# Edge gathers that read their indices in place, and 125-row transfers made as 112 and 13 rows, in a four-layer graph network

### Which function is being tuned?

```python
# layer 0, applied twice (4 heads of 64)
h = (x @ W).reshape(n, HEADS, HID)
e = leaky_relu(a_s[src] + a_d[dst], 0.2)
ex = exp(e - segment_max(e, dst)[dst])
alpha = ex / segment_sum(ex, dst)[dst]
out = segment_sum(h[src] * alpha, dst) + b

# layer 1
proj = x @ W2.T
out = relu(x @ W1.T + segment_sum(proj[src], dst))

# layer 2 (1 head, LeakyReLU 0.01, edge attributes in the score)
a = leaky_relu(sum((h[src] + e) * attn, -1), 0.01)
out = relu(segment_sum(h[src] * softmax_over_dst(a), dst))

# layer 3, applied twice (32 heads of 8): keys and messages gathered by src
# each layer then: x = x + out + mix(layernorm(x)); x = x + experts(layernorm(x))
```

### Which lines change?

Layers 0 and 2 no longer use the loop with a run-time counter for their gathers: the program writes out all 52 chunks, and each gather reads its column of indices from `e_src` directly. The copies and the tile `ix` are gone there; layer 3 keeps them. Layer 1 does the same with its 104 groups. The second part makes each transfer of 125 rows (stores of tables, of expert inputs and of the output, loads of kept rows, and the first load of x) as two transfers, of 112 and of 13 rows, and doubles the counts that are waited for.

```diff
+PA = 112
 ...
-        ix = ph.sb("ix", [128, 2 * NB, CT], I32)
+        ix = ph.sb("ix", [128, 2 * NB, CT], I32) if kind == "hgt" else None
 ...
-            piped(gp, NCH, [(0, indices), (1, gather)], 2 * NB)
+            if kind == "hgt":
+                piped(gp, NCH, [(0, indices), (1, gather)], 2 * NB)
+            else:
+                for k in range(NCH):
+                    if k >= NB:
+                        gp.wait_ge(s_out, CT * (k - NB + 1))
+                    for j in range(CT):
+                        gp.indirect_dma_start(g[:, k % NB, j, 0:W], None, table,
+                                              bass.IndirectOffsetOnAxis(ap=idx[:, k * CT + j:k * CT + j + 1].bitcast(U32), axis=0)).then_inc(s_g[k % NB], 16)
 ...
-                    sp.dma_start(to, rows_out).then_inc(s_stored[b], 16)
+                    sp.dma_start(to[0:PA], rows_out[0:PA]).then_inc(s_stored[b], 16)
+                    sp.dma_start(to[PA:P], rows_out[PA:P]).then_inc(s_stored[b], 16)
 ...
-                    sp.dma_start(out[P * t:P * t + P, :], x[:, t, :]).then_inc(s_out, 16)
+                    sp.dma_start(out[P * t:P * t + PA, :], x[0:PA, t, :]).then_inc(s_out, 16)
+                    sp.dma_start(out[P * t + PA:P * t + P, :], x[PA:P, t, :]).then_inc(s_out, 16)
 ...
-            def indices(i, b):
-                if later(i, RB):
+            for i in range(NG):
+                if i >= RB:
                     gp.wait_ge(s_out, EG * (i - RB + 1))
-                gp.tensor_copy(ix[:, b, :], core.e_src[:, bass.ds(i * EG, EG)]).then_inc(s_ix, 1)
-
-            def gather(i, b):
-                gp.wait_ge(s_ix, i + 1)
-                gp.nop(nofuse=True)
                 for j in range(EG):
-                    gp.indirect_dma_start(g[:, b, j, :], None, table,
-                                          bass.IndirectOffsetOnAxis(ap=ix[:, b, j:j + 1].bitcast(U32), axis=0)).then_inc(s_g[b], 16)
-            piped(gp, NG, [(1, gather), (0, indices)], 8)
+                    gp.indirect_dma_start(g[:, i % RB, j, :], None, table,
+                                          bass.IndirectOffsetOnAxis(ap=core.e_src[:, i * EG + j:i * EG + j + 1].bitcast(U32), axis=0)).then_inc(s_g[i % RB], 16)
```

More of the change, by code:

```diff
@@ L1267, in take @@
                 if mode == "pass" and later(t, 4):
-                    v.wait_ge(s_stored[b], 4 * (t - b) if not isinstance(t, int) else 16 * (t // 4))
+                    v.wait_ge(s_stored[b], 8 * (t - b) if not isinstance(t, int) else 32 * (t // 4))
                 if mode == "copy" and bias is None:
@@ L1296, in store @@
                         rows_out, to = dst[:, bass.ds(t, 1), 0:table.shape[1]].rearrange("p o c -> p (o c)"), table[bass.ds(t * P, P), :]
-                    sp.dma_start(to, rows_out).then_inc(s_stored[b], 16)
+                    sp.dma_start(to[0:PA], rows_out[0:PA]).then_inc(s_stored[b], 16)
+                    sp.dma_start(to[PA:P], rows_out[PA:P]).then_inc(s_stored[b], 16)
                 each(sp, NT, store, 4)
                 for b in range(4):
-                    sp.wait_ge(s_stored[b], 16 * ((NT - b + 3) // 4))
+                    sp.wait_ge(s_stored[b], 32 * ((NT - b + 3) // 4))
 def weights(core, ph, name, M, *srcs):
@@ L1782, in _ @@
                         sp.wait_ge(s_x, t - 3)
-                    sp.dma_start(back[:, t % 4, :], part["back"][P * t:P * t + P, :]).then_inc(s_back[t % 4], 16)
+                    sp.dma_start(back[0:PA, t % 4, :], part["back"][P * t:P * t + PA, :]).then_inc(s_back[t % 4], 16)
+                    sp.dma_start(back[PA:P, t % 4, :], part["back"][P * t + PA:P * t + P, :]).then_inc(s_back[t % 4], 16)
                 if t < NT and out is not None:
                     sp.wait_ge(s_x, t + 1)
-                    sp.dma_start(out[P * t:P * t + P, :], x[:, t, :]).then_inc(s_out, 16)
+                    sp.dma_start(out[P * t:P * t + PA, :], x[0:PA, t, :]).then_inc(s_out, 16)
+                    sp.dma_start(out[P * t + PA:P * t + P, :], x[PA:P, t, :]).then_inc(s_out, 16)
                 if t < NT and keep is not None:
                     sp.wait_ge(s_xn, t + 1)
-                    sp.dma_start(keep[0][P * t:P * t + P, :], xn[:, t, :]).then_inc(keep[1], 16)
+                    sp.dma_start(keep[0][P * t:P * t + PA, :], xn[0:PA, t, :]).then_inc(keep[1], 16)
+                    sp.dma_start(keep[0][P * t + PA:P * t + P, :], xn[PA:P, t, :]).then_inc(keep[1], 16)
                 t = i - 5
@@ L1794, in _ @@
                         sp.wait_ge(s_half, t + 1)
-                    sp.dma_start(table[P * t:P * t + P, :], rows[:, t % 4, :] if passing else dst[:, t, 0:table.shape[1]]).then_inc(s_store[t % 4], 16)
+                    made = rows[:, t % 4, :] if passing else dst[:, t, 0:table.shape[1]]
+                    sp.dma_start(table[P * t:P * t + PA, :], made[0:PA]).then_inc(s_store[t % 4], 16)
+                    sp.dma_start(table[P * t + PA:P * t + P, :], made[PA:P]).then_inc(s_store[t % 4], 16)
             if table is not None:
                 for b in range(4):
-                    sp.wait_ge(s_store[b], 16 * ((NT - b + 3) // 4))
+                    sp.wait_ge(s_store[b], 32 * ((NT - b + 3) // 4))
             if out is not None:
-                sp.wait_ge(s_out, 16 * NT)
+                sp.wait_ge(s_out, 32 * NT)
         if fetch:
@@ L1882, in _ @@
                     if t >= 4:
-                        act.wait_ge(s_store[t % 4], 16 * (t // 4))
+                        act.wait_ge(s_store[t % 4], 32 * (t // 4))
                     act.copy(rows[:, t % 4, 512:passing], out1[:, t % B1, 1, 0:passing - 512]).then_inc(s_half, 1)
@@ L1966, in _ @@
                         if back is not None:
-                            v.wait_ge(s_back[t % 4], 16 * (t // 4 + 1))
+                            v.wait_ge(s_back[t % 4], 32 * (t // 4 + 1))
                             v.drain()
@@ L1999, in _ @@
                         if t >= 4:
-                            v.wait_ge(s_store[t % 4], 16 * (t // 4))
+                            v.wait_ge(s_store[t % 4], 32 * (t // 4))
                         v.tensor_copy(rows[:, t % 4, 0:min(passing, 512)], out1[:, t % B1, 0, 0:min(passing, 512)])
@@ L2267, in gather @@
                                           ).then_inc(s_x[b], 16)
-                gp.wait_ge(s_tx, 16 * NT)
+                gp.wait_ge(s_tx, 32 * NT)
                 for t in range(TT):
@@ L2382, in _ @@
                         v.tensor_reduce(w[i][:, :, D + 4 * k:D + 4 * k + 4], tmp[:, i, k, :, :].rearrange("p k (h c) -> p k h c", h=4), AX.X, ALU.add)
-                v.wait_ge(s_first, 16)
+                v.wait_ge(s_first, 32)
                 v.drain()
@@ L2447, in layer1 @@
         RB = 8
-        ix = pe_.sb("ix", [128, 8, EG], I32)
         g = pe_.sb("g", [128, RB, EG, D])
@@ L2462, in layer1 @@
         side = pe_.psum("side", [128, 4, 512])
-        s_ix, s_here, s_out, s_added = (pe_.sem(n) for n in ("ix_ready", "here", "out", "added"))
+        s_here, s_out, s_added = (pe_.sem(n) for n in ("here", "out", "added"))
         s_g = [pe_.sem(f"g_in{b}") for b in range(RB)]
@@ L2837, in _ @@
             def _(sp):
-                sp.dma_start(x[:, :, :], nodes(ins["x"])).then_inc(s_first, 16)
+                sp.dma_start(x[0:PA, :, :], nodes(ins["x"])[0:PA, :, :]).then_inc(s_first, 16)
+                sp.dma_start(x[PA:P, :, :], nodes(ins["x"])[PA:P, :, :]).then_inc(s_first, 16)
         sort_edges(core, keep)
```

### Where does the old version spend its time?

How to read it: one execution, slowest core, us unless ns; L and a number is a source line. 1 busy time by engine, 2 the same in 40 slices (tenths; PEclk the granted TensorE clock), 3 DMA queues, 4 the chain that set the end, 5 groups by cost and what they waited for, 6 DMA issues and landing times. The chain is left out here.

```text
span 7816.4 us, 109527 instructions
## 1 busy us (share of the span) xinstructions
PE 5146.3 (66%) x21617; PEld 3624.5 (46%) x21618; DVE 4929.8 (63%) x12062; ACT 2667.4 (34%) x6461; POOL 3569.9 (46%) x3776
## 2 busy tenths in 40 slices
PE   4762667567746956676756664876777767776764
PEld 4762334334424834556733344853444444444443
DVE  6875677767766157543366665157999549996453
ACT  2551455144511210002213311224777137772321
POOL 1774677067700257760147710234666026661014
PEclk9999777777778987787856776999999899998777
DMA  2541444144411943335624411965777137772036
GB/s 83 163 145 53 116 126 125 22 120 125 125 17 49 314 121 87 88 82 212 215 78 107 106 22 31 321 192 173 211 211 208 34 124 212 210 211 72 21 98 199
DMA packets 516240, 1021.81 MB, mean 131 GB/s; under 512 B 135829, under 2 KB 276930, under 8 KB 507278
## 3 DMA queue, kind: packets, MB, share of 16 engines
q0 software_dynamic: 191360, 489.21, 23.3%
q1 hardware_dynamic: 294095, 497.29, 19.7%
q10 hardware_dynamic: 30528, 32.52, 1.2%
HBM read 928.22 MB, written 90.27 MB: 130 GB/s over the span
## 5 line engine op out<-in xcount | busy, mean ns | idle before, releaser
L731 POOL DMA_INDIRECT l_hgt_ep_g<-l_tkm,l_hgt_ep_ix x832 | 924.3, 1111 | 439.5 <-PE l_hgt_ep_out L816 235.9
L731 POOL DMA_INDIRECT l_gat_ep_g<-l_gat_th,l_gat_ep_ix x832 | 844.5, 1015 | 240.1 <-issue 232.4
L816 PE MATMUL l_gat_ep_out<-l_gat_ep_g,l_gat_ep_here 128*126 128x264 f32 x1664 | 686.0, 554 | 160.9 <-DVE l_gat_acc L965 152.4
L816 PEld LDWEIGHTS l_gat_ep_out<-l_gat_ep_g,l_gat_ep_here 128*126 128x126 f32 x1664 | 376.8, 256 | 382.5 <-DVE l_gat_acc L965 310.9
L2315 DVE TENSOR_TENSOR f_moe_experts_yb<-f_moe_experts_py,f_moe_experts_b2s 128x256 f32<-128x256 f32 x208 | 88.4, 425 | 719.3 <-PE f_moe_experts_py L2298 700.9
L2266 POOL DMA_INDIRECT f_moe_experts_xg<-f_moe_tx,f_moe_tok x208 | 196.4, 944 | 743.2 <-PE f_moe_experts_px L2279 626.8
L816 PE MATMUL l_hgt_ep_out<-l_hgt_ep_g,l_hgt_ep_here 128*126 128x288 f32 x1664 | 500.2, 424 | 53.5 <-DVE l_hgt_ep_g L951 52.2
L855 ACT COPY l_gat_ep_stage<-l_gat_ep_out 30x264 f32<-30x264 f32 x832 | 308.7, 372 | 563.2 <-PE l_gat_ep_out L816 551.5
L2486 POOL DMA_INDIRECT l_edges_g<-l_table,l_edges_ix x416 | 413.8, 995 | 179.9 <-issue 100.2
L2330 ACT ACTIVATE f_moe_experts_ht<-f_moe_experts_phid,f_moe_experts_b1b 128x128 f32<-128x128 f32 x848 | 242.0, 372 | 734.6 <-PE f_moe_experts_phid L2289 730.1
L524 POOL DMA_INDIRECT recs<-place_stage,place_pos x392 | 425.0, 1084 | 138.5 <-issue 117.4
(11 more groups left out here) (603 smaller groups left out, 11877.5 us busy)
## 6 DMA issues: line engine op xcount, KB each, us to landing
l_hgt_ep_hot<-locrow SPq DMA_DIRECT2D x208, 256.0 KB, 4.9
f_moe_experts_w1b<-in_L_ffn_w SPq DMA_DIRECT2D x32, 1024.0 KB, 6.8
f_moe_experts_w2b<-in_L_ffn_w SPq DMA_DIRECT2D x32, 1024.0 KB, 7.6
f_moe_experts_w1b<-in_L_ffn_w SPq DMA_DIRECT2D x64, 512.0 KB
f_moe_experts_w2b<-in_L_ffn_w SPq DMA_DIRECT2D x64, 512.0 KB
f_moe_experts_w1b<-in_L_ffn_W SPq DMA_DIRECT2D x56, 512.0 KB, 4.8
f_moe_experts_w2b<-in_L_ffn_W SPq DMA_DIRECT2D x56, 512.0 KB, 4.9
l_gat_ep_hot<-locrow SPq DMA_DIRECT2D x104, 256.0 KB
```

Source lines behind the costliest of these rows:

```text
L731: gp.indirect_dma_start(g[:, b % NB, j, 0:W], None, table, bass.IndirectOffsetOnAxis(ap=ix[:, b, j:j + 1].bitcast(U32), axis=0)).then_inc( ...
L816: pe.matmul(out[:, t % 4, 0:WO], here[:, b % 2, t, :], g[:, b, t, F:F + WO], start=True, stop=True).then_inc(s_out, 1)
```

### How fast was the old version?

| | before |
|---|---|
| time, median of 3 (lowest to highest) | 7814.15 us (7812.76 to 7823.77) |
| profiled execution, its own time | 7818.18 us |
| its span | 7816.4 us |
| PE busy | 5146.3 us (66%) |
| DVE busy | 4929.8 us (63%) |
| ACT busy | 2667.4 us (34%) |
| POOL busy | 3569.9 us (46%) |
| gathers of layer 0, two passes, 832 | busy 844.5 us; first and last start 821.0 and 2157.4 us |
| gathers of layer 1, 416 | busy 413.8 us; first and last start 2878.6 and 3496.1 us |
| gathers of layer 2, 416 | busy 397.6 us; first and last start 3994.1 and 4520.4 us |

### Did it help?

The edit saved 1.9% of the run time.

The change made the kernel faster: 7670.43 us, the median of four runs (7665.73 to 7673.33), against 7813.45 us for the kernel before. The ratio is 0.9813 with a 95% interval of 0.9801 to 0.9825, so 137 to 155 us less, and 143 us by the medians. That is 1.9% of the time, clear of the interval and still under 2%. The forecast was 7695 us, 1.5% less than before.

What follows compares the result with a forecast made beforehand. GpSimd's gather issue was taken to bound the edge stages of layers 0 to 2. Gains of 72, 47 and 4 us less a tenth gave 111, plus 8 for transfers: 119 us, 7814 to 7695, range 7660 to 7735 us.

Steps and rivals of the forecast that it cites:

- GpSimd sets the pace in the edge stages: Edge stages of layers 0, 1 and 2: the kernel runs at GpSimd's gather issue rate; layer 1 slack is 94.6 us.
- the tenth that the prediction took off for a new limit: Gathers of layers 0 to 2: a tenth off the gain as TensorE and VectorE near being the limit, leaving 111 us.
- the way to 7860 us: Unrolled gathers: instruction fetches add 0.1 us to each of 1664, costing 166 us; chance of slower 0.02.
- Layer 1, forecast 72 us: Layer 1: 103 copies cost 25.1 us and 77.7 us of waiting; 31 us come back as gaps, 72 us gained.
- Layer 0, forecast 47 us: Layer 0, two passes: a 594 ns copy less 0.14 us of gap gives 0.45 us for each of 104, 47 us.
- Layer 2, forecast 4 us: Layer 2: removing each copy gains 0.06 us and a little, 52 times, about 4 us.
- The transfers, forecast 8 us: Split transfers: mostly hidden beside compute, 8 us gained in all, nothing counted for the second issue on SyncE.
- about eight phase ends: Last stores landing at phase ends: splitting gives a few us at each if 125 rows use DMA engines badly; 8 us counted.

### Why was the prediction right, and which of its terms were not?

**The verdict and the time.** The forecast was 7695 us with a range of 7660 to 7735; 7670 us was measured. The main cause is that GpSimd's index copies and the waits behind them are gone from stages in which GpSimd's issue sets the pace: with the gathers changed alone the kernel took 7698.5 us against 7805.4 us, 107 us less. The second cause is the transfers of 125 rows: with them alone made as 112 and 13 rows the kernel took 7773.5 us, 32 us less by the medians and 28 (19 to 38) by the ratio of the runs. For the load of x the trace shows that 125 rows kept 5 of 16 DMA engines busy (a share of 0.31); for the stores that is inferred from shorter waits.

**GpSimd sets the pace in the edge stages.** This step was right. Before, GpSimd waited 1.2 us for a consumer in all of layer 1 while TensorE waited 94.6 us for rows. After, TensorE's wait for rows in layer 1 is 21.0 us:

```profile
PE l_edges_out L2507 <- DMA l_edges_g<-l_table,keep_e_src: 21.0, 5, 10.5
```

Most of the slack is used up, but not all. No gap in front of a gather inside the edge stages of layers 0 to 2 is longer than 0.31 us after the change, so GpSimd still waits for nobody, and the tenth that the prediction took off for a new limit was not needed. That the written-out gathers might each cost 0.1 us more, the way to 7860 us, did not come: with the loops written out and the copies kept the time was 0.9997 of before, and in the kernel after the gap in front of a gather is 0.30 us as it was.

**Layer 1, forecast 72 us.** The forecast was 25.1 us of copies and 47 us of waits behind them. The gathers' stage lost 85.8 us. The copies gave their 25.1 us as forecast, idle time in front of gathers fell by 53.5 us, and the gathers themselves took 7.6 us less, for which the forecast had no term. Most of it needed no removal: with copies issued one group ahead and nothing else changed, the kernel took 7739.1 us, 66 us less.

**Layer 0, forecast 47 us.** Its two passes lost 10.5 and 12.9 us, half of that. The step that failed is the one that took the whole 594 ns of a copy, less a gap longer by 0.14 us, as time that comes back. The mean over both passes is 545 ns, and most of it was GpSimd waiting for a VectorE product with both operands in SBUF, a wait that does not go away with the copy (SBUF and PSUM are the two on-chip memories that hold the kernel's tiles). With copies gone, the gathers met the same products: their busy time rose from 844.5 to 862.5 us. The books close: 56.6 us of copies gone, 18.0 us more in gathers, about 13 us more in gaps (240.1 against 252.8 us, as forecast), 26 us gained by busy and idle time, 23 by the passes' ends. That the wait sets the copy's length was shown by letting the product read one operand from PSUM in the kernel before: copies fell to 198 ns and the kernel took 7755.0 us, 49 us less by the medians and 59 (43 to 74) by the ratio, though no copy was removed.

**Layer 2, forecast 4 us.** 4.9 us were measured: 10.5 us of copies gone, 6 us more in gaps.

**The transfers, forecast 8 us.** By its factor this was the largest miss: 28 us by the ratio, 19 to 38. Two things failed. The sum had no term for the first load of x, which is not a store at the end of a phase but stands in front of the loads of edge indices, with nothing beside it; it delayed the first work of VectorE from 24.8 to 36.4 us. And about eight phase ends were priced at 8 us in sum, although the prediction itself spoke of a few us at each, and the waits on landings added up to 39.4 us before; they are 10.1 us after.

So layer 1 and the transfers were taken too low, by 14 and 20 us, and layer 0 too high by 24 us; with the tenth that was not needed, 12 us, and 1 us of layer 2, this makes 23 of the 25 us between forecast and measured time. The mechanism was right, but that the total came so close is partly luck: errors of 24 and 34 us cancel.

### What carries over to other kernels?

An engine that issues gathers all the time is a bottleneck even if its busy share is 46%: look at whether it ever waits for anyone, and then at each small instruction between the gathers. Place an index copy at least one group ahead of its reader; that alone gave 66 us here. Make the bulk of a transfer a row count that 16 divides, as with 112 of 125 rows here, and first of all in transfers that stand in front of everything else. When a short operation of GpSimd takes three times as long in one stage as in another, look at what VectorE runs at that moment: here the copy was waiting for it, and when it was removed its neighbours waited in its place. Moving one operand of VectorE's long product to PSUM took the wait away, and was worth more in layer 0 than removing the copies.

### What did the runs show of the hardware that was not expected?

The load of 125 rows ran at 104 GB/s with a DMA share of 0.31, that of 112 and 13 rows at 233 GB/s with 1.00, and that of 124 rows and 1 row at 60 GB/s with 0.24. While the slow one ran, the next transfer on SyncE was held at issue: 22.81 us before, 43.93 us for the second part of the 124 and 1 rows. With 112 and 13 rows the second part was held 4.78 us.

A gather that starts during a VectorE product of two SBUF tensors ends 0.82 us after it: up to 2.0 us in place of 0.95. The same product with one operand in PSUM takes the same 1.22 us and leaves the gather at 0.94. Eight operations with a single SBUF tensor, one behind the other, stretched a gather to 2.10 us, so a second SBUF tensor is not the only thing that holds one.
